# GpSimd drains its queue behind the last gather, and the second edge stage turns its masked chunks one by one

## The chip, the cores and the metric

One core of one Trainium2 chip runs the kernel. The metric is the device time of one execution in microseconds, as a median over runs. Traces come from one profiled execution, whose own time stands beside them.

## The reference, cut to what matters

Two layers of a graph network over 12,500 nodes with 128 features and 212,500 edges sorted by destination. The part that the change touches is the edge part of the second layer, and its end:

```python
h = relu(layernorm(x))
bf = exp(-128 * (dist[:, None] - muk) ** 2)
bf = ssp(bf @ W1 + b1);  bf = ssp(bf @ W2 + b2)        # ssp(x) = softplus(x) - log 2
msg = h[src] * edge_feat * bf * cut                    # 212,500 x 128
node_h = segment_prod(msg, dst, num_segments=N)        # product over the edges of a node
out = x + ssp(node_h @ W3 + b3)
```

The first layer gathers `h[src]` in the same way, adds `edge_attr`, takes the relu and sums by destination.

## The kernel before, in words

Edges are cut into batches of 512 (`B`), padded to 416 batches (`NB`). A batch is four chunks (`T` = 4) of 128 edges. Nodes are cut into 25 groups (`NG`) of 512. Each engine has its own program, written out by hand; they meet only at semaphores, and every engine takes its instructions in the order in which they are written. `pipeline` runs a stage's steps `s`, the first eight and the last ones unrolled, those between in a loop of four steps.

The program runs: a norm of all groups; the first edge stage (416 batches); the first layer's dense part over 25 groups, which writes the normalised rows to `h1_dram`; the second edge stage (416 batches); and the last dense part over 25 groups, where TensorE multiplies by `W13` (line 610), VectorE and ScalarE take turns (lines 884, 484, 486, 888), GpSimd adds (line 346) and SyncE stores (line 304). At the exit of the block (line 75 of the profile) every engine has a drain, and then all wait for each other.

In the second edge stage (`edges_1`), by batch `b`:

- GpSimd (line 315) gathers four chunks of 128 rows of `h1_dram` by `src_i` with one indirect DMA each, into one of four buffers `ga` (in the profile a part of `work`). Before batch `b` it waits until ScalarE has masked batch `b - 4`, that is, for a count of `b - 3`.
- ScalarE waits until all four have landed, and for TensorE's turn of the batch two before. It then writes each chunk twice: times `cut_start` (line 471, into `start_rows`, a part of `work`) and times `cut_rest` (line 473, into `rest_rows`, which is `message`). The two masks tell the first edge of a node from its others. At the end of the batch it raises `masked` once.
- TensorE, one step later, waits for `masked` and turns (transposes, line 493) the four chunks of `start_rows` into one bank and the four of `rest_rows` into another, and raises `h_turned`. In the same step it turns the scan of the batch before that (line 493 too), and for the batch before that one it forms the window sum (lines 593, 596, 599).
- VectorE multiplies both banks by the edges' filter (lines 867, 868), which SyncE has brought in (line 298), runs the product scan (line 872), builds the one-hot tile of another batch (line 216) and multiplies the window into `acc` (line 855).
- ScalarE copies the turned scan back (line 464).

GpSimd's list for the stage is unrolled: 1664 gathers, and behind them its 25 sums of the last part. The last batch holds 20 real edges; the other 492 are padding and gather row 0.

Of the kernel before, what the change touches and what calls it, by code (L numbers as in the profile page):

```python
# [11 lines left out]
ACT = mybir.ActivationFunctionType  # L12
AX_X = mybir.AxisListType.X

P = 128
T = 4
# [14 lines left out]
def fills(b, slot, ring, per):  # L31

    return per // ring * (b - slot) + per


def wait(engine, semaphore, count):

    if not isinstance(count, int) or count > 0:
        engine.wait_ge(semaphore, count)  # L39


def landed(n, slot, ring, per=16):

    return per * len(range(slot, n, ring))
# [16 lines left out]
def program(nc, x_rows, x_cols, src_t, dst_t, prev_t, next_t, dst_rows, base, dist_t, dist_rows,  # L61
# [13 lines left out]
    with ExitStack() as ctx:  # L75
        def sb(name, shape, dt=F32):
            return ctx.enter_context(nc.sbuf_tensor(name, shape, dt))

        def sem(name):
            return ctx.enter_context(nc.semaphore(name))  # L80
# [4 lines left out]
        def cut_up(tile, first, n, width=B):  # L85

            return [tile[:, first + i * width:first + (i + 1) * width] for i in range(n)]


        bank = [ctx.enter_context(nc.psum_tensor(f"bank{i}", [P, B], F32)) for i in range(8)]  # L90


        ident = sb("ident", [P, P])
# [16 lines left out]
        cut_rest = sb("cut_rest", [P, NC])  # L110
# [30 lines left out]
        ga = cut_up(work, 0, 4)  # L141
        start_rows, scan_rows = cut_up(work, 4 * B, 2), cut_up(work, 6 * B, 2)
        rest, rest_rows, scan = cut_up(work, 12 * B, 4), mb, fo
# [49 lines left out]
        masked, h_turned, start_done, rest_done, scanned = (sem(n) for n in (  # L193
            "masked", "h_turned", "start_done", "rest_done", "scanned"))
# [24 lines left out]
        def in_edge_order(tile):  # L219

            return tile.rearrange("f (p t) -> f t p", t=T)

        def live(s, lag, n):
            return not isinstance(s, int) or 0 <= s - lag < n
# [12 lines left out]
        def x1_of(g):  # L237
            return x1[:, g * B:(g + 1) * B]
# [71 lines left out]
        @block.gpsimd  # L310
        def _(pool):
            def gather(tiles, b, table, landed_in):

                for t in range(T):
                    pool.indirect_dma_start(  # L315
                        out=tiles(b)[:, t * P:(t + 1) * P], out_offset=None, in_=table,
                        in_offset=bass.IndirectOffsetOnAxis(ap=src_i[:, b * T + t:b * T + t + 1], axis=0)).then_inc(landed_in[b % 4], 16)

            x_flat = x_rows.rearrange("g p (t f) -> (g p t) f", t=T)
            pool.dma_start(src_i[:], src_t).then_inc(src_in, 16)  # L320
            pool.wait_ge(src_in, 16)
            for b in range(NB):
                if b == PRE:
                    pool.wait_ge(a_norm, NG)
                    for k in range(2):
                        pool.wait_ge(h0_out[k], landed(NG, k, 2))
                wait(pool, added, b - RING + 1)
                gather(lambda b: held[:, b % RING * B:(b % RING + 1) * B], b, x_flat if b < PRE else h0_dram, g0_in)
                if b >= 1:
                    pool.wait_ge(g0_in[(b - 1) % 4], fills(b - 1, (b - 1) % 4, 4, 64))  # L330
                    pool.sem_inc(rows_in, 1)  # L331
            pool.wait_ge(g0_in[(NB - 1) % 4], fills(NB - 1, (NB - 1) % 4, 4, 64))
            pool.sem_inc(rows_in, 1)

            for g in range(NG):
                pool.wait_ge(b_hid, g + 1)
                nc.gpsimd.memset(acc[:, g * B + 1:(g + 1) * B + 1], 1.0).then_inc(acc_ones, 1)
            for k in range(2):
                pool.wait_ge(h1_out[k], landed(NG, k, 2))
            for b in range(NB):  # L340
                wait(pool, masked, b - 3)
                gather(lambda b: ga[b % 4], b, h1_dram, g1_in)

            for g in range(NG):
                pool.wait_ge(c_ssp, g + 1)
                nc.gpsimd.tensor_tensor(x1_of(g), top[g % 4], x1_of(g), ALU.add).then_inc(c_sum, 1)  # L346

        @block.scalar
        def _(act):
# [37 lines left out]
            for s in range(NG + PRE + 3):  # L387
                if s == NG + 8:
                    first_bells()
                if live(s, 3, NG + PRE):  # L390
                    j, k = s - 3, (s - 3) % 2
# [46 lines left out]
            for s in range(NG + 4):  # L438
# [4 lines left out]
                if live(s, 4, NG):  # L443
                    j, k = s - 4, s % 2
# [14 lines left out]
            def edges_1(s, u):  # L459
                if live(s, 3, NB):  # L460
                    b, k = s - 3, (u - 3) % 2
                    wait(act, scan_turned, b + 1)
                    wait(act, win1, b - 1)
                    nc.scalar.activation(scan_rows[k], bank[4 + k][:], ACT.Copy).then_inc(scan_copied, 1)
                if live(s, 0, NB):
                    k = u % 2
                    wait(act, g1_in[u], fills(s, u, 4, 64))
                    wait(act, h_turned, s - 1)
                    for t in range(T):
                        act.wait_ge(cuts_ready, 1)  # L470
                        nc.scalar.activation(start_rows[k][:, t * P:(t + 1) * P], ga[u][:, t * P:(t + 1) * P], ACT.Copy,  # L471
                                             scale=cut_start[:, bass.ds(s * T + t, 1)])
                        last = nc.scalar.activation(rest_rows[k][:, t * P:(t + 1) * P], ga[u][:, t * P:(t + 1) * P], ACT.Copy,  # L473
                                                    scale=cut_rest[:, bass.ds(s * T + t, 1)])
                    last.then_inc(masked, 1)

            act.wait_ge(b_norm, NG)
            for k in range(2):
                act.wait_ge(h1_out[k], landed(NG, k, 2))
            pipeline(act, NB, 3, edges_1)  # L480

            for g in range(NG):
# [6 lines left out]
        def _(pe):  # L489

            def turn(out_bank, tile_of):
                for t in range(T):
                    last = nc.tensor.transpose(out_bank[:, t * P:(t + 1) * P], tile_of(t), ident[:])  # L493
                return last

            pe.wait_ge(first_in, FIRST)
            for s in range(NG):
                k = s % 2
                wait(pe, a_norm, s + 1)
                wait(pe, a_acc, s - 3)  # L500
                for t in range(T):
                    last = nc.tensor.transpose(in_edge_order(bank[s % 4][:])[:, t, :], mb[k][:, t * P:(t + 1) * P], ident[:])
# [5 lines left out]
            for c in range(T):  # L508
                last = nc.tensor.matmul(bank[4 + c][:, 0:CH], ones[:], bad[:, c * CH:(c + 1) * CH],
                                        start=True, stop=True)  # L510
# [45 lines left out]
            for s in range(NG + 2):  # L556
                if live(s, 0, NG):
                    k = s % 2
                    wait(pe, b_relu, s - 1)
                    nc.tensor.matmul(bank[k][:], w01[:], acc[:, s * B + 1:(s + 1) * B + 1], start=True, stop=True).then_inc(b_hid, 1)  # L560
                if live(s, 1, NG):
                    j, k = s - 1, (s - 1) % 2
# [9 lines left out]
            def edges_1(s, u):  # L572
                if live(s, 1, NB):

                    b, k = s - 1, (u - 1) % 2
                    wait(pe, masked, b + 1)
                    wait(pe, scanned, b - 1)
                    turn(bank[k], lambda t: start_rows[k][:, t * P:(t + 1) * P])
                    turn(bank[2 + k], lambda t: rest_rows[k][:, t * P:(t + 1) * P]).then_inc(h_turned, 1)
                if live(s, 2, NB):  # L580

                    b, k = s - 2, u % 2
                    wait(pe, scanned, b + 1)
                    wait(pe, scan_copied, b - 1)
                    turn(bank[4 + k], lambda t: scan[k][:, t * P:(t + 1) * P]).then_inc(scan_turned, 1)
                if live(s, 3, NB):

                    b, k = s - 3, (u - 3) % 2
                    window = bank[6][:, 0:WIDE]
                    wait(pe, hot1, b + 1)  # L590
                    wait(pe, acc1, b)

                    nc.tensor.matmul(window, ones_bf[0:1, :], ones_bf[0:1, 0:WIDE], start=True, stop=False)
                    halves = hot[k].bitcast(BF16).rearrange("p (t w two) -> p t w two", t=T, two=2)
                    for t in range(T):
                        nc.tensor.matmul(window, minus_bf[:], halves[:, t, :, 1], start=False, stop=False)
                    wait(pe, scan_copied, b + 1)
                    for t in range(T):
                        last = nc.tensor.matmul(window, scan_rows[k][:, t * P:(t + 1) * P],  # L599
                                                hot[k][:, t * WIDE:(t + 1) * WIDE], start=False, stop=(t == T - 1))  # L600
                    last.then_inc(win1, 1)

            pe.wait_ge(b_norm, NG)
            pipeline(pe, NB, 3, edges_1)


# [345 lines left out]
```

## Time and profile before

| | |
|---|---|
| three runs | 4334.01, 4333.85 and 4329.24 us (median 4333.85) |
| profiled execution, its own time | 4329.91 us |
| its span, from the first instruction to the last | 4328.1 us |
| busy in the span | TensorE 81%, VectorE 74%, ScalarE 68%, GpSimd 74% |
| mean granted TensorE clock | 0.876 of full |
| second edge stage and the last part | from 2181.7 us to the end |

A busy share is an average over stages with different limits. The clock is given as a share of the full 2.4 GHz; its two levels are 1.0 and 0.5 of it. GpSimd's busy time is the time in which it makes the gathers' descriptors; the data land later. "PEld" is TensorE's weight load, a "q" behind an engine's name its sequencer, and "L" a line of the kernel.

### The profile page before, as it was taken

The numbers are of one execution on the slowest core, as the hardware profiler recorded it, in microseconds if no ns is written. First come the engines' busy times: TensorE is split into PE (matmuls) and PEld (weight loads), VectorE is DVE, ScalarE is ACT, GpSimd is POOL, SyncE is SP. The second block draws the span as 40 slices with busy tenths as digits, with TensorE's granted clock in tenths as the row PEclk, the third lists the DMA queues.
The fourth block names the chain that finished last, engine by engine and source line by source line (L and its number), as shares of the span: only waits on it lengthen the run. The fifth ranks groups of instructions, "written<-read, shape, count | busy, mean of one in ns | idle before, by whom it ended". The sixth has DMA issues, their size and how long they took to land.

```text
span 4328.1 us, 81282 instructions
## 1 busy us (share of the span) xinstructions
PE 3495.2 (81%) x18246; PEld 2439.5 (56%) x18246; DVE 3193.7 (74%) x6016; ACT 2951.2 (68%) x6313; POOL 3197.3 (74%) x3383
## 2 busy tenths in 40 slices
PE   3899998898888888888857777777777777777776
PEld 1455554455444445454446666666666666666664
DVE  8899998888888888888765665565665665556566
ACT  7999987777777777777655555555555555555555
POOL 6777777777777777777367777777777777777776
PEclk9899999999999999999977777777777778777788
DMA  7677776666666666666533333333333333333333
GB/s 230 199 244 245 244 241 210 205 213 210 212 210 210 206 210 213 211 209 209 183 113 105 106 104 105 106 104 105 106 104 105 106 105 105 106 103 106 106 106 101
DMA packets 334534, 694.83 MB, mean 161 GB/s; under 512 B 79472, under 2 KB 80496, under 8 KB 333808
## 3 DMA queue, kind: packets, MB, share of 16 engines
q1 hardware_dynamic: 225648, 472.55, 32.6%
q0 software_dynamic: 106640, 219.17, 20.6%
q10 hardware_dynamic: 2160, 2.31, 0.2%
q14 instruction: 75, 0.61, 0.1%
q8 instruction: 11, 0.18, 0.0%
HBM read 565.01 MB, written 128.71 MB: 160 GB/s over the span
## 4 chain that ended last, share of the span: by engine, by line
POOL 57%; issue 26%; DMA 7%; DVE 6%; DVEq 2%; ACT 2%; PE 1%; POOLq 0%; SPq 0%; ACTq 0%
POOL work L315 36%; POOL held L315 20%; DMA held<-h,src_i 6%; DVE work L750 1%; DVEq L708 1%; DVE work L216 1%; DMA h<-message 1%; ACT message L369 1%; DVE message L782 1%; DVE work L787 1%; DVE stats L641 1%; ACT held L369 0%; POOL held L346 0%; DVEq L39 0%; DVE work L759 0%
## 5 line engine op out<-in xcount | busy, mean ns | idle before, releaser
L315 POOL DMA_INDIRECT work<-h,src_i x1664 | 1576.8, 948 | 520.5 <-issue 506.5
L315 POOL DMA_INDIRECT held<-h,src_i x1592 | 1502.3, 944 | 489.0 <-issue 456.0
L493 PE MATMUL bank<-ident,work 128*128 128x128 f32 x4992 | 977.4, 330 | 545.2 <-ACT message L473 544.1
L471 ACT ACTIVATE work<-work,cut_start 128x128 f32<-128x128 f32 x1664 | 648.5, 390 | 872.5 <-DMA work<-h,src_i 858.9
L493 PEld LDWEIGHTS bank<-ident,work 128*128 128x128 f32 x4992 | 724.7, 170 | 837.0 <-ACT message L473 426.4
L867 DVE TENSOR_TENSOR bank<-bank,work 128x512 f32<-128x512 f32 x416 | 290.9, 699 | 753.9 <-PE bank L493 739.0
L407 ACT ACTIVATE work<-work 128x1024 f32<-128x1024 f32 (+1 forms) x418 | 440.2, 1053 | 420.3 <-DVE work L759 418.2
L473 ACT ACTIVATE message<-work,cut_rest 128x128 f32<-128x128 f32 x1664 | 641.9, 386 | 0.0
L535 PE MATMUL bank<-work,ident 128*128 128x512 f32 x832 | 461.1, 636 | 151.7 <-DVE message L782 151.0
L527 PEld LDWEIGHTS bank<-work,message 128*128 128x128 f32 x3328 | 407.8, 191 | 301.8 <-ACT message L431 137.3
L599 PE MATMUL bank<-work 128*128 128x64 f32 x3328 | 544.7, 316 | 0.0
L872 DVE TENSOR_TENSOR_SCAN work<-work,bank 128x512 f32<-128x512 f32 x416 | 507.6, 1220 | 14.4
L759 DVE SCALAR_TENSOR_TENSOR work<-work,bank 128x1024 f32<-128x1024 f32 (+1 forms) x418 | 502.7, 1203 | 6.8 <-ACT work L414 4.3
L599 PEld LDWEIGHTS bank<-work 128*128 128x128 f32 x3328 | 499.1, 230 | 0.0
L517 PE MATMUL bank<-work,w 128*128 128x512 f32 x832 | 464.0, 641 | 41.4 <-DVE work L750 26.4
L782 DVE TENSOR_TENSOR message<-held,bank 128x512 f32<-128x512 f32 x416 | 283.8, 682 | 232.3 <-POOLq L331 212.4
L527 PE MATMUL bank<-work,message 128*128 128x64 f32 x3328 | 446.1, 277 | 7.0 <-DVE acc L768 6.0
L546 PE MATMUL bank<-work,w 128*128 128x512 f32 x832 | 429.2, 598 | 1.4 <-DVE work L754 1.4
L216 DVE TENSOR_TENSOR work<-bank,place 128x256 f32<-128x256 f32 x832 | 344.0, 413 | 62.7 <-PE bank L599 51.2
L493 PE MATMUL bank<-ident,message 128*128 128x128 f32 x1664 | 355.0, 354 | 0.0
L750 DVE SCALAR_TENSOR_TENSOR work<-bank,c11m,work 128x512 f32<-128x512 f32 x416 | 309.8, 745 | 9.4 <-issue 3.3
L754 DVE SCALAR_TENSOR_TENSOR work<-bank,c12m,work 128x512 f32<-128x512 f32 x416 | 307.7, 740 | 0.0
(97 smaller groups left out, 4075.4 us busy)
## 6 DMA issues: line engine op xcount, KB each, us to landing
work<-in_dist_rows SPq DMA_DIRECT2D x208, 512.0 KB
work<-in_edge SPq DMA_DIRECT2D x416, 256.0 KB
filtered_edges<-work SPq DMA_DIRECT2D x416, 256.0 KB
work<-filtered_edges SPq DMA_DIRECT2D x416, 256.0 KB
work<-h,src_i POOLq DMA_INDIRECT x1664
held<-h,src_i POOLq DMA_INDIRECT x1592
h<-message SPq DMA_DIRECT2D x50, 256.0 KB, 2.7
work<-in_x_rows SPq DMA_DIRECT2D x25, 256.0 KB, 4.6
```

The lines of the kernel that those rows point to most:

```text
L315: pool.indirect_dma_start(out=tiles(b)[:, t * P:(t + 1) * P], out_offset=None, in_=table, in_offset=bass.IndirectOffsetOnAxis(ap=src_i[:, ...
L407: nc.scalar.activation(z, z, ACT.Ln, bias=0.5, scale=0.5).then_inc(log_pair, 1)
L471: nc.scalar.activation(start_rows[k][:, t * P:(t + 1) * P], ga[u][:, t * P:(t + 1) * P], ACT.Copy, scale=cut_start[:, bass.ds(s * T + t, 1)])
L473: last = nc.scalar.activation(rest_rows[k][:, t * P:(t + 1) * P], ga[u][:, t * P:(t + 1) * P], ACT.Copy, scale=cut_rest[:, bass.ds(s * T + ...
L493: last = nc.tensor.transpose(out_bank[:, t * P:(t + 1) * P], tile_of(t), ident[:])
L517: nc.tensor.matmul(bank[k][:], w11[:], basis[u // 2][:, k * B:(k + 1) * B], start=True, stop=True).then_inc(z1_done, 1)
L527: last = nc.tensor.matmul(bank[6][:, 0:WIDE], mb[k][:, t * P:(t + 1) * P], hot[k][:, t * WIDE:(t + 1) * WIDE], start=(t == 0), stop=(t == ...
L535: nc.tensor.matmul(bank[5][:], ident[:], eb[r], start=True, stop=True).then_inc(e_copied, 1)
L546: nc.tensor.matmul(bank[2 + k][:], w12[:], a1[k], start=True, stop=True).then_inc(z2_done, 1)
L599: last = nc.tensor.matmul(window, scan_rows[k][:, t * P:(t + 1) * P], hot[k][:, t * WIDE:(t + 1) * WIDE], start=False, stop=(t == T - 1))
L759: V.scalar_tensor_tensor(z, z, EXP_CAP, cap_column.to_broadcast([P, z.shape[1]]), ALU.min, ALU.min).then_inc(cap_pair, 1)
L872: V.tensor_tensor_scan(scan[k], rest[r], bank[k][:], 0.0, ALU.mult, ALU.add).then_inc(scanned, 1)
```

## The change

Two edits. On GpSimd a `drain` stands behind the last gather of the second edge stage, ahead of the 25 sums. On ScalarE `masked` is raised behind each chunk's second mask, 4 times a batch, and GpSimd's wait counts in chunks. On TensorE the turn of a batch goes chunk by chunk: a wait for the chunk, its transpose from `start_rows`, its transpose from `rest_rows`; before, it was one wait, four transposes from `start_rows` and four from `rest_rows`.

```diff
             for b in range(NB):
-                wait(pool, masked, b - 3)
+                wait(pool, masked, T * (b - 3))
                 gather(lambda b: ga[b % 4], b, h1_dram, g1_in)
+            pool.drain()
...
-                        last = nc.scalar.activation(rest_rows[k][:, t * P:(t + 1) * P], ga[u][:, t * P:(t + 1) * P], ACT.Copy,
-                                                    scale=cut_rest[:, bass.ds(s * T + t, 1)])
-                    last.then_inc(masked, 1)
+                        nc.scalar.activation(rest_rows[k][:, t * P:(t + 1) * P], ga[u][:, t * P:(t + 1) * P], ACT.Copy,
+                                             scale=cut_rest[:, bass.ds(s * T + t, 1)]).then_inc(masked, 1)
...
                     b, k = s - 1, (u - 1) % 2
-                    wait(pe, masked, b + 1)
                     wait(pe, scanned, b - 1)
-                    turn(bank[k], lambda t: start_rows[k][:, t * P:(t + 1) * P])
-                    turn(bank[2 + k], lambda t: rest_rows[k][:, t * P:(t + 1) * P]).then_inc(h_turned, 1)
+                    for t in range(T):
+                        columns = slice(t * P, (t + 1) * P)
+                        wait(pe, masked, T * b + t + 1)
+                        nc.tensor.transpose(bank[k][:, columns], start_rows[k][:, columns], ident[:])
+                        last = nc.tensor.transpose(bank[2 + k][:, columns], rest_rows[k][:, columns], ident[:])
+                    last.then_inc(h_turned, 1)
```

## Rows read from the trace of the kernel before

**Rows 1.** The page's chain that ended last, by engine and by line.

```profile
POOL 57%; issue 26%; DMA 7%; DVE 6%; DVEq 2%; ACT 2%; PE 1%; POOLq 0%; SPq 0%; ACTq 0%
POOL work L315 36%; POOL held L315 20%; DMA held<-h,src_i 6%; DVE work L750 1%; DVEq L708 1%; DVE work L216 1%; DMA h<-message 1%; ACT message L369 1%; DVE message L782 1%; DVE work L787 1%; DVE stats L641 1%; ACT held L369 0%; POOL held L346 0%; DVEq L39 0%; DVE work L759 0%
```

**Rows 2.** GpSimd by line, 2300 to 4200 us: count, busy, mean ns, idle before.

```profile
L315 POOL DMA_INDIRECT work<-h,src_i x1523 | 1437.0, 944 | 464.1 <-issue 464.1
```

**Rows 3.** Waits, 2300 to 4200 us: total us, times, longest.

```profile
ACT work L471 <- DMA work<-h,src_i: 787.5, 381, 2.4
DVE bank L867 <- PE bank L493: 671.4, 367, 3.1
PE bank L493 <- ACT message L473: 473.7, 344, 2.6
...
PEld bank L593 <- issue: 100.0, 380, 0.3
```

**Rows 4.** One stretch: PE, PEld, DVE, ACT, POOL busy; clock; DMA share.

```profile
2300.00:2800.00 500.00, 375.21 (x2496) 330.24 (x2495) 300.51 (x501) 293.25 (x904) 377.93 (x401) 0.78 0.38 105
```

**Rows 5.** TensorE in order of time, two batches: start, us, what.

```profile
3006.23 0.66 PE L493 MATMUL bank<-ident,work 128*128 128x128 f32 x4 [0.54 <-ACT message L473]
...
3007.96 1.08 PE L599 MATMUL bank<-work 128*128 128x64 f32 x8
...
3016.40 1.12 PE L493 MATMUL bank<-ident,work 128*128 128x128 f32 x4 [0.46 <-ACT message L473]
...
3019.52 1.95 PE L599 MATMUL bank<-work 128*128 128x64 f32 x8
...
3021.28 1.12 PE L493 MATMUL bank<-ident,work 128*128 128x128 f32 x4
```

**Rows 6.** The chain that ended last, 4230 us to the end.

```profile
4264.32 5.09 DMA work<-h,src_i
```

**Rows 7.** All engines in order of time, from the last batch's landing.

```profile
4269.43 0.40 ACT L471 ACTIVATE work<-work,cut_start 128x128 f32<-128x128 f32 x1 [4.63 <-DMA work<-h,src_i]
...
4271.49 0.39 ACT L473 ACTIVATE message<-work,cut_rest 128x128 f32<-128x128 f32 x1
...
4271.93 1.11 PE L493 MATMUL bank<-ident,work 128*128 128x128 f32 x4 [3.19 <-ACT message L473]
...
4272.84 1.06 PE L493 MATMUL bank<-ident,message 128*128 128x128 f32 x4
...
4273.94 0.70 DVE L867 TENSOR_TENSOR bank<-bank,work 128x512 f32<-128x512 f32 x1 [4.61 <-PE bank L493]
...
4275.26 1.22 DVE L872 TENSOR_TENSOR_SCAN work<-work,bank 128x512 f32<-128x512 f32 x1
...
4276.53 0.66 PE L493 MATMUL bank<-ident,work 128*128 128x128 f32 x4 [0.48 <-DVE work L872]
```

**Rows 8.** Line 75, the exit: duration ns min/median/max, first and last start us.

```profile
L75 PEldq DRAIN  x1: 1175/1175/1175, 4312.5 to 4312.5; - x1
...
L75 POOLq DRAIN  x1: 9882/9882/9882, 4318.0 to 4318.0; - x1
...
L75 SPq DRAIN  x1: 7/7/7, 4321.6 to 4321.6; - x1
```

**Rows 9.** The same view of the start of the program.

```profile
L944 POOLq DRAIN  x1: 186/186/186, 0.3 to 0.3; - x1
```

**Rows 10.** Order of time, GpSimd's last sum.

```profile
4318.03 1.26 POOL L346 TENSOR_TENSOR held<-work,held 128x512 f32<-128x512 f32 x1 [0.18 <-DVE work L888]
```

**Rows 11.** DMA issues, 4265 us on: KB each, median us to landing.

```profile
out_cols<-held SPq DMA_DIRECT2D x25, 256.0 KB, 2.0
```

**Rows 12.** Waits of SyncE, 4319 us on.

```profile
SPq L75 <- PEq L75: 6.5, 1, 6.5
```

**Rows 13.** The last stretch, columns as in rows 4.

```profile
4321.60:4328.10 6.50, 0.00 (x0) 0.00 (x0) 0.00 (x0) 0.00 (x0) 0.00 (x0) 0.50 0.00 0
```

**Rows 14.** Waits of GpSimd, 4240 us on.

```profile
POOL held L346 <- DVE work L888: 21.7, 13, 19.6
```

## The prediction, made before the changed kernel was run

> **What bounds the kernel now.** I read five kinds of view, from the whole to the end. First the page's chain of work that ended last, by engine and by line [rows 1]: GpSimd holds over half of the span, nearly all of it on line 315, the indirect gathers, and the next share is "issue", time in which the engine waits for nothing that is shown. Second, the groups of instructions of GpSimd in the steady part of the second edge stage [rows 2]: 1523 gathers, 944 ns each, with 464.1 us idle between them, all of it "issue". So one gather costs 0.944 + 0.305 = 1.249 us, a batch of four 4.99 us, and GpSimd waits for no other engine there. Third, the waits of the same stretch, of all engines [rows 3]: ScalarE waits for the gathers' landing, VectorE waits for the turns, TensorE waits for the masks. All three stand still once per batch, behind GpSimd. Fourth, the stretch by engine [rows 4]: in 500 us TensorE is busy 75%, VectorE 60%, ScalarE 59%, at a granted clock of 0.78 of full.
>
> So the 416 batches of the stage last 416 x 4.99 us whatever TensorE does inside a batch, as long as its part stays below 4.99 us. Two batches in the order of time show how near that is [rows 5]. At the higher of its two clock levels the batch runs from 3006.23 to 3009.04, 2.8 us. At the lower one, a batch starts at 3016.40 and its last matmul ends at 3021.47, 5.07 us, a little over 4.99, and the next turn starts at once at 3021.28 without a wait. A granted clock of 0.78 is a mix of the two levels, about 56% of the time at the higher (0.5 + 0.5 x 0.56), so the mean need is about 0.56 x 2.8 + 0.44 x 5.07 = 3.8 us of 4.99.
>
> Nothing in the steady part can be won by an earlier turn. What is left are the two ends, where the pipe runs empty. There I read the chain of the last 100 us, the order of time, and, because the span goes on after the last useful instruction, the instructions of line 75, the exit of the block.
>
> **The change, part 1: turning chunk by chunk.** In the steady part I cost it at nothing: GpSimd's gathers cover it. What it adds is three more waits per batch on TensorE and the same 8 transposes in another order; ScalarE's masks, their order, and their wait for all four gathers of the batch are unchanged (only a semaphore is raised four times instead of once). GpSimd's own wait asks for the same moment, 4 x (b - 3) chunks. Queued behind the new waits on TensorE are the turn of the scan of the batch before and the window of the one before that; they would be released by the whole-batch wait now too, at the same last mask, and after it two transposes stand ahead of them instead of eight. So they come earlier, not later.
>
> The gain is in the last batch. Its last gather is issued at 4264.32 and lands 5.09 us later [rows 6]. The masks run 4269.43 to 4271.88, the eight transposes start at 4271.93, the last one ends at 4273.90, and VectorE, idle for 4.61 us, starts at 4273.94 [rows 7]. After the change six of the eight are done while the masks still come (eight masks start within 4271.49 - 4269.43, 0.29 us apart, so a pair comes every 0.59 us, and a pair of transposes takes about half of the 1.11 us of four), and two remain. At the lower clock level four start 0.91 us apart from the next four, so one start is 0.22 us behind the other and one transpose lasts 1.06 - 3 x 0.22 = 0.40: two end 0.62 us after 4271.93, at 4272.55, not 4273.90. Gain 1.35 us. Bounds: at the higher level four take 0.66 [rows 7], and two no less than half of it, 0.33, gain 1.64; if the last wait costs TensorE what a stop of "issue" costs it ahead of line 593, 100.0 us over 380 or 0.26 us [rows 3], the gain is 1.09. I take 1.35, since the rows of that very place are at the lower level. It passes on whole: VectorE's scan at 4275.26 follows its own two products, TensorE's next turn at 4276.53 follows the scan's end at 4276.48, and the scan's turn of batch 414, which now stands behind eight transposes, stands behind two. What is late next is that same chain, 1.35 us earlier.
>
> **Part 2: the drain.** The trace of before has two drains of GpSimd. At the start of the program, behind small constants and ahead of every gather, it takes 186 ns [rows 9]. At the exit of the block it is recorded from 4318.0 for 9882 ns [rows 8], so to 4327.88. GpSimd's last sum ends at 4318.03 + 1.26 = 4319.29 [rows 10], which leaves 8.59 us in which the drain waits for no instruction. SyncE's drain in the same place is 7 ns [rows 8]. What else could hold the end there? The last store is issued behind that sum, at 4319.3, and lands 2.0 us later [rows 11], SyncE's drain is at 4321.6 [rows 8], and then SyncE waits 6.5 us [rows 12]; the view names TensorE's queue as releaser, but TensorE's drain is recorded at 4312.5 for 1.2 us [rows 8] and had long been done, so it is the engine whose drain ends at 4327.88. From 4321.60 to 4328.10 no engine and no DMA does anything [rows 13]. So 6.3 us of the span (4327.88 - 4321.6) are GpSimd's drain and nothing else.
>
> What in it costs 8.59 us no row says. Between the cheap drain and the dear one lie 3328 gathers and 50 other instructions (25 memsets of an accumulator, 25 sums), and all gathers have landed 50 us before the dear one. I read it as bookkeeping for the gathers' queue, which is done at the first drain behind them. If so, the new drain takes it over: it starts behind the last gather, at 4265.27, and ends at 4265.27 + 8.59 = 4273.9, or, if it must first wait for the landing at 4269.4, at 4278.0. GpSimd is next needed when VectorE's line 888 gives it the first sum: it now stands idle 19.6 us for that [rows 14], until 4284.84, and 1.35 us less after part 1, until 4283.5. Both ends fit with 5.5 us to spare, so the work is covered; without that cover it would cost its 8.59 us on the path. Queued behind it on GpSimd are only these 25 sums, for which SyncE's stores and, four groups on, VectorE wait. The drain at the exit then costs between nothing and 0.19 us behind the last sum, which ends 2.3 us before SyncE is done. Gain: 6.3 us, and not 8.59, since the last store then sets the end. The bounds of this term: 0, if the exit's drain is as long as now, and 6.3.
>
> The Trainium skill (VectorE: DVE Perf Modes, "The DRAIN you can't avoid") says that the drains which the preamble and postamble put on all five engines take a constant 12 ns or so. For SyncE the row agrees (7 ns), for GpSimd's at the exit it does not (9882 ns). By the rule alone a drain has no price, none could be moved, and the change would give 1.35 us; that is rival B's result.
>
> **Sum.** 1.35 + 6.3 = 7.65 us. The profiled execution's own time is 4329.91 us (span 4328.1 and 1.8 around it), giving 4322.3. The three timed runs are 4334.01, 4333.85 and 4329.24: two levels some 4.5 us apart, the profiled one at the lower. The median less 7.65 is 4326.2, the mean of the four less 7.65 is 4324.1; I predict 4325.
>
> **Rivals.** A, the forecast: both gains, 4325 (4321.3 to 4326.5 by level), chance 0.64. For it: the 186 ns against 9882 ns, and a 6.5 us stretch with nothing else in it.
>
> B, the exit's drain is not shortened: its price hangs on something that comes after the gathers too (the 25 sums, or a fixed price at the end of a program), or it is paid anew at each drain. For it: the cheap drain has no sum ahead of it either, so the rows do not separate sums from gathers. Against it: sums of 1.27 us each leave nothing outstanding, 25 of them are few beside 3328 gathers. Result: 1.35 us faster, 4332.5; 0.27. A drain shortened in part lies between A and B.
>
> C, slower: the early drain is not covered. It decides once the drain lasts longer than 18.2 us (4265.27 to 4283.5); at the end gaining 7.65 us it would have to last over 25.9 us for a loss, and with B's end over 19.6 us. No row shows a GpSimd instruction or drain longer than 9.88 us. With a drain of 30 us and a dear exit as well the time is 4333.85 + 30 - 19.6 = 4344; 0.03.
>
> D, slower: TensorE becomes the bound. If each of the three further waits costs it the 0.26 us of an "issue" stop and they are not hidden in ScalarE's pace, a batch at the lower clock level takes 5.07 + 0.79 = 5.86 us, 0.87 over GpSimd's 4.99. Were the clock at the lower level throughout, that is 416 x 0.87 = 362 us, 4696. It decides from 4.99 us per batch on, and at the present mix the need is 3.8 + 0.79 = 4.6. Against it too: the transposes move into ScalarE's 2.45 us of masks, where TensorE idles today. 0.03.
>
> The remaining 0.03 is for the change doing nothing, the turn's gain lost again in the 25 last groups.
>
> **How the numbers follow.** Executions of this kernel differ by 0.1% and its measurement tells from no change what is over 0.2%, 8.7 us. A is 7.65 us, just within it, and with a median that falls on either level between 7.65 and some 12 us faster: about half of A counts as faster, 0.33, plus 0.02 of B; same 0.60; slower 0.05 from C and D. The range reaches from the lower level with the highest gain (6.3 + 1.64; 4329.24 - 7.94 = 4321.3, and somewhat under for scatter) to B at the median: 4320.5 to 4332.5. That leaves out C, D, and B above the median.
>
> **What would show it.** In the profile after: a GpSimd drain record behind the last gather, of 8 to 13 us; the exit's drain ending some 0.2 us behind the last sum; SyncE's wait at line 75 gone; the span ending 0.2 us behind SyncE. VectorE's line 867 in the last batch starting 0.7 us behind the last mask instead of 2.06. Gathers still 4.99 us a batch, idle only on "issue". The prediction is wrong if the exit's drain is still 9 us (B), or if GpSimd waits for masks in the steady part (D).

## The result, and the profile after

The changed kernel takes 4327.23 us in the median of 22 runs, the kernel before 4334.02 us in 22 runs beside it. The ratio is 0.9986, with a 95% interval of 0.998 to 0.9991: by it 6.1 us faster, between 3.9 and 8.7; the two medians differ by 6.8. The predicted change of 7.65 us lies in that interval, the median in the stated range. The profiled execution took 4327.90 us, its span 4326.1, only 2.0 us less than the profiled one of before.

The exit of the block, line 75, in the same view as [rows 8], and the drain behind the last gather (line 343 now):

```profile
L75 PEldq DRAIN  x1: 1175/1175/1175, 4316.8 to 4316.8; - x1
...
L75 POOLq DRAIN  x1: 1372/1372/1372, 4322.3 to 4322.3; - x1
...
L75 SPq DRAIN  x1: 7/7/7, 4325.9 to 4325.9; - x1
```

```profile
L343 POOLq DRAIN  x1: 23547/23547/23547, 4252.8 to 4252.8; - x1
```

The exit's drain is 1.37 us long, and 1.3 of that is the last sum, for which it waits: it ends 0.07 us behind it. SyncE's last wait ahead of the exit (line 308) is for the landing of the last store, and from its drain to the end of the span 0.2 us are left, where SyncE stood 6.5 us before [rows 12]:

```profile
SPq L308 <- DMA out_cols<-held: 1.6, 1, 1.6
SPq L75 <- PEq L75: 0.2, 1, 0.2
```

The new drain is recorded for 23.5 us, but most of that is no price: GpSimd's sequencer reaches it at 4252.8, while the last twelve gathers are still in the engine's queue. What counts is where it ends, 4252.77 + 23.55 = 4276.32, against the end of the last gather. The order of time of GpSimd:

```profile
4266.80 0.95 POOL L315 DMA_INDIRECT work<-h,src_i  x1 [0.30 <-issue]
4289.14 1.27 POOL L347 TENSOR_TENSOR held<-work,held 128x512 f32<-128x512 f32 x1 [21.39 <-DVE work L891]
```

4276.32 - 4267.75 = 8.57 us, with 12.8 us to spare before the first sum, and that sum waits for VectorE, not for the drain.

The turn in the last batch, all engines in order of time, against [rows 7]:

```profile
4273.56 0.39 ACT L474 ACTIVATE message<-work,cut_rest 128x128 f32<-128x128 f32 x1
...
4273.99 0.47 PE L580 MATMUL bank<-ident,work 128*128 128x128 f32 x1
...
4274.26 0.42 PE L581 MATMUL bank<-ident,message 128*128 128x128 f32 x1
...
4274.72 0.70 DVE L870 TENSOR_TENSOR bank<-bank,work 128x512 f32<-128x512 f32 x1 [3.25 <-PE bank L581]
```

VectorE starts 0.77 us behind the last mask (4273.56 + 0.39), where it was 2.06 us. That is a gain of 1.29 us. The profiles of the experiments below bear it out. The same distance is 0.77 to 0.78 us in four more with chunks in the last batch (the changed kernel again, the chunked turn alone, in the last batch alone, the drain without cover). It is 2.05 to 2.12 us in three more with one wait (the kernel before again, the drain alone, one wait in the new order).

GpSimd in the steady part, against [rows 2], and the first 500 us by engine, against [rows 4]:

```profile
L315 POOL DMA_INDIRECT work<-h,src_i x1522 | 1437.5, 944 | 463.7 <-issue 463.7
```

```profile
2300.00:2800.00 500.00, 449.06 (x2510) 345.13 (x2511) 302.68 (x502) 292.78 (x900) 378.12 (x401) 0.69 0.38 105
```

The pace of the gathers is the same, and GpSimd waits for nobody. But TensorE, with the same 2500 matmuls, is busy 449 us of 500 and not 375, at a granted clock of 0.69 and not 0.78. It costs nothing there. Every timed execution shows this: the mean clock of the whole span is 0.82 to 0.84 in all of them with the chunked turn in every batch, and 0.87 to 0.88 in all without it or with it in the last batch alone. Where the two profiles differ against the forecast is behind the last batch. From VectorE's first product there to GpSimd's first sum, columns as in rows 4:

```profile
4274.72:4289.14 14.42, 13.51 (x56) 9.29 (x54) 5.84 (x11) 3.26 (x6) 0.00 (x1) 0.58 0.01 2
```

It is 14.42 us at a clock of 0.58; before, from 4273.94 to 4284.84, 10.90 us. The difference of the two spans in full, from the starts of the same instructions in both: the second stage begins 1.1 us later, its gathers take 1.4 us longer, the last one lands 0.4 us sooner, the turn gives 1.3, the stretch behind it takes 3.5 more, the sums take the same, the exit gives 6.3: +1.1 + 1.4 - 0.4 - 1.3 + 3.5 - 6.3 = -2.0. Is the 3.5 the change's doing? That was the first question for the chip.

### The profile page after: what moved, and what is told of

Same layout as the page of the kernel before. It is cut to its first block, busy times and chain, and to the rows that moved or that the text cites. A ratio compares the mean times of both kernels' runs of the same rounds, so it can differ in the third digit from the quotient of the medians.

```text
span 4326.1 us, 82091 instructions
## 1 busy us (share of the span) xinstructions
PE 3799.2 (88%) x18246; PEld 2491.1 (58%) x18246; DVE 3199.8 (74%) x6016; ACT 2953.3 (68%) x6313; POOL 3200.5 (74%) x3383
## 4 chain that ended last, share of the span: by engine, by line
POOL 55%; issue 25%; DMA 8%; DVE 6%; ACT 2%; DVEq 2%; PE 1%; POOLq 0%; SPq 0%; ACTq 0%
POOL work L315 36%; POOL held L315 19%; DMA held<-h,src_i 7%; DVE work L753 2%; DVEq L711 1%; DMA h<-message 1%; DVE work L216 1%; ACT message L370 1%; DVE message L785 1%; DVE work L790 1%; ACT held L370 1%; DVEq L39 0%; POOL held L347 0%; DVEq L799 0%; DVE work L762 0%
## 5 line engine op out<-in xcount | busy, mean ns | idle before, releaser
L580 PE MATMUL bank<-ident,work 128*128 128x128 f32 x1664 | 671.1, 403 | 242.1 <-ACT message L474 160.6
L493 PEld LDWEIGHTS bank<-ident,work 128*128 128x128 f32 x3328 | 536.7, 179 | 233.1 <-DVE work L790 175.1
L493 PE MATMUL bank<-ident,work 128*128 128x128 f32 x3328 | 658.3, 334 | 0.5 <-DVE work L875 0.5
L602 PE MATMUL bank<-work 128*128 128x64 f32 x3328 | 623.7, 349 | 0.0
L580 PEld LDWEIGHTS bank<-ident,work 128*128 128x128 f32 x1664 | 307.2, 185 | 534.3 <-ACT message L474 490.2
L581 PE MATMUL bank<-ident,message 128*128 128x128 f32 x1664 | 609.4, 366 | 0.0
L602 PEld LDWEIGHTS bank<-work 128*128 128x128 f32 x3328 | 573.7, 259 | 0.0
L875 DVE TENSOR_TENSOR_SCAN work<-work,bank 128x512 f32<-128x512 f32 x416 | 507.5, 1220 | 14.4
```

The lines of the kernel that those rows point to most:

```text
L580: nc.tensor.transpose(bank[k][:, columns], start_rows[k][:, columns], ident[:])
L581: last = nc.tensor.transpose(bank[2 + k][:, columns], rest_rows[k][:, columns], ident[:])
L875: V.tensor_tensor_scan(scan[k], rest[r], bank[k][:], 0.0, ALU.mult, ALU.add).then_inc(scanned, 1)
```

## The experiments

**The drain alone.** The kernel before with one line more:

```diff
                 gather(lambda b: ga[b % 4], b, h1_dram, g1_in)
+            pool.drain()
```

> The kernel before with the drain alone. My theory (two independent parts: the exit's drain is worth 6.3 us, and the turning in chunks gives 1.3 us at the last batch but costs some 3.5 us more there since TensorE's clock sits at its lower level in the tail): 6.3 us faster than before, granted clock 0.78 in the steady part as before, tail from VectorE's first product to the first sum 10.9 us. Rival (the two parts act together, or the run-to-run levels made the profile after look slow): the same 6.3 us, but the chunked turn alone is then faster than before too.

4325.12 us (11 runs) against 4332.04, ratio 0.998 (0.9971 to 0.9989): by it 8.7 us faster, by the medians 6.9. The interval of 4.8 to 12.6 us holds 6.3. Its exit:

```profile
L75 POOLq DRAIN  x1: 1367/1367/1367, 4319.8 to 4319.8; - x1
```

Steady clock 0.77 to 0.78. But the stretch behind the last batch took 14.69 us here, without any chunked turn:

```profile
4271.90:4286.59 14.69, 13.77 (x55) 9.52 (x54) 5.75 (x11) 3.13 (x6) 0.00 (x0) 0.54 0.01 2
```

So the theory that the chunked turn costs 3.5 us there was in doubt at once.

**The chunked turn alone.** The changed kernel without its drain:

```diff
-            pool.drain()
```

> The changed kernel without its drain, so the chunked turn alone. My theory: between no change and 2.5 us slower than before (1.3 gained behind the last mask, up to 3.5 lost by the lower clock in the tail), the exit's drain recorded with some 9.9 us again, clock 0.70 in the steady part. Rival, by the prediction: 1.35 us faster, the low clock of the tail a chance of the one profile.

4329.14 us (11 runs), ratio 0.9993 (0.9984 to 1.0002): 3.0 us faster, not clear of nothing. The exit's drain is back, and the turn's effect on the clock is there without the drain:

```profile
L75 POOLq DRAIN  x1: 9883/9883/9883, 4317.2 to 4317.2; - x1
```

```profile
2300.00:2800.00 500.00, 452.47 (x2514) 346.48 (x2512) 302.94 (x502) 292.70 (x900) 378.08 (x401) 0.68 0.38 105
```

The drain carries nearly all of the gain. The sign of the turn's part fits 1.3 us faster and speaks against a loss of 2.5; a size of 1.3 us the runs cannot show.

**Chunk by chunk in the last batch alone.** On TensorE:

```diff
                     wait(pe, scanned, b - 1)
+                    if isinstance(b, int) and b == NB - 1:
...
+                    else:
+                        wait(pe, masked, T * b + T)
+                        turn(bank[k], ...)
+                        last = turn(bank[2 + k], ...)
                     last.then_inc(h_turned, 1)
```

> The changed kernel, but TensorE turns chunk by chunk in the last batch alone; for all other batches it waits for the whole batch and turns as before. The drain stays. My theory: the steady clock goes back to 0.78, the tail runs mostly at the higher level, both gains are kept: 7.6 us faster than before and 1 to 3 us faster than the changed kernel. Rival (the clock of the tail is not set by what the stage did before): the same as the changed kernel.

4325.12 us, ratio 0.9985 (0.9976 to 0.9994). The steady part is as before the change (375 us busy, clock 0.78), and the tail ran at the lower level all the same, 14.68 us:

```profile
2300.00:2800.00 500.00, 374.80 (x2499) 329.28 (x2499) 300.30 (x501) 293.16 (x903) 378.10 (x401) 0.78 0.38 105
```

```profile
4272.35:4287.03 14.68, 13.77 (x54) 9.47 (x53) 5.67 (x10) 3.13 (x6) 0.00 (x0) 0.50 0.01 2
```

My theory fell: what the stage does does not decide the level behind it. In time the kernel is not told apart from the changed one.

**One wait, the new order of transposes.**

```diff
+                    wait(pe, masked, T * b + T)
                     for t in range(T):
                         columns = slice(t * P, (t + 1) * P)
-                        wait(pe, masked, T * b + t + 1)
```

> The changed kernel, but one wait for all four chunks stands ahead of the eight transposes; their new order (start, rest, start, rest) stays. Theory 1 (the clock fell because TensorE's work is spread over the time of the masks): steady clock 0.78 again, time as with the drain alone, 6.3 us faster than before. Theory 2 (the order of the transposes makes it): steady clock 0.70 and TensorE busy 89% as in the changed kernel.

4326.07 us, ratio 0.9989 (0.998 to 0.9998), and in the steady part:

```profile
2300.00:2800.00 500.00, 379.15 (x2503) 333.82 (x2502) 300.57 (x500) 292.53 (x900) 377.78 (x402) 0.77 0.38 105
```

Theory 1 holds: with the order of the change but one wait the clock is that of before. It is the spreading over the masks that lowers it, not the order.

**The changed kernel and the kernel before, once more each.**

> The changed kernel once more, for a second profile and times beside the others. The stretch from VectorE's first product of the last batch to GpSimd's first sum took 14.4 to 14.7 us in five profiles of kernels with and without the change and 10.9 us in the one profile of before. If the level of the clock there is chance, this one may show either; if the chunked turn set it, 14.4 again. Time 6 us below before.

> The kernel before once more, for a second profile. The exit's drain is recorded with 9.9 us again and 8.6 us lie behind the last sum. The stretch from VectorE's first product of the last batch to the first sum is 10.9 or 14.4 to 14.7 us; seen with the change at either length, it is chance and not the change's.

The changed kernel took 4322.77 us (11 runs) against 4332.51, ratio 0.998 (0.9971 to 0.9989). The stretch behind the last batch, first in the changed kernel, then in the kernel before:

```profile
4270.60:4281.48 10.88, 9.21 (x56) 5.90 (x54) 5.74 (x11) 3.29 (x6) 0.00 (x0) 0.95 0.01 2
```

```profile
4269.24:4283.93 14.69, 13.78 (x55) 9.53 (x54) 5.76 (x11) 3.13 (x6) 0.00 (x1) 0.53 0.01 2
```

The lengths have changed sides. Before and after, each kernel shows both 10.9 us (clock 0.95 to 0.96) and 14.4 to 14.7 us (0.53 to 0.58). Over nine profiles with the old padding the stretch is short in two of the four with the chunked turn in every batch, and in one of the five others. So nothing ties the 3.5 us to the change. What sets the level there the runs do not say. One profile against one profile could not have measured a change of 7 us.

**The drain without cover.** It stands ahead of the thirteenth sum:

```diff
-            pool.drain()
...
                 pool.wait_ge(c_ssp, g + 1)
+                if g == 12:
+                    pool.drain()
```

> The changed kernel with the drain moved from behind the last gather to ahead of the thirteenth of the 25 sums. My theory: the price is that of the first drain behind the gathers wherever it stands, 8.6 us, and there nothing covers it, since GpSimd is due every 2.8 us for two sums: the last part grows by some 7 to 8.6 us, the exit's drain stays short, and the time is 7 to 8.6 us above the changed kernel, about that of the kernel before. Rival (the price has to do with the wait for the end of the program): the drain in the middle is under 1 us and the exit's is 8.6 us.

4333.22 us (10 runs), ratio 1.0004 (0.9995 to 1.0013) to the kernel before: the gain is gone, and it is 10.5 us above the changed kernel measured beside it (4322.77), or 6.0 above its first 22 runs (4327.23), with some 4 us of uncertainty on either ratio. The drain, and GpSimd's waits behind the last gather:

```profile
L347 POOLq DRAIN  x1: 8562/8562/8562, 4299.3 to 4299.3; - x1
```

```profile
POOL held L348 <- DVE work L892: 19.5, 8, 18.3
POOL held L348 <- issue: 8.8, 1, 8.8
```

One gap of 8.8 us, which the view calls "issue", since it knows no instruction that would end it. From the first sum's start to the last's it is 40.58 us and not 33.21: of the 8.56 us 7.4 stay on the path, which the difference of the times allows. The exit's drain is 1.37 us again. So the price is paid once, wherever the first drain behind the gathers stands, and the cover is what the change wins by.

**What the price hangs on.** First seven drains more at seven places (two in a row behind batch 39, one at the end of the first edge stage, then behind batches 0, 20 and 119 of the second):

```diff
+                if b == 39:
+                    pool.drain()
+                    pool.drain()
...
+            pool.drain()
             for g in range(NG):
                 pool.wait_ge(b_hid, g + 1)
...
                 gather(lambda b: ga[b % 4], b, h1_dram, g1_in)
+                if b in (0, 20, 119):
+                    pool.drain()
```

> The changed kernel with seven more drains on GpSimd, read by when each ends against the gather ahead of it: in the first edge stage two in a row behind batch 39 (160 gathers since the start) and one at the stage's end (1504 further), in the second behind batches 0, 20 and 119 (4, 80 and 396 gathers) and the usual one (1184). My theory, bookkeeping per gather: the price grows with the gathers since the last drain, 2.6 ns each from 8.57 us over 3328, so 0.4, 0, 3.9, 0, 0.2, 1.0 and 3.0 us. Rival, a fixed price of the first drain behind any gather: 8.6 us each time, and about nothing only for the second of the two in a row.

From the last gather's end to the drain's end: 5.96 us for 160 gathers since the last drain, 0.05 for the second in a row, 8.24 for 1504, 1.79 for 4, 6.59 for 80, 6.91 for 396, 5.91 for 1184. Both theories fell. Some of it is a wait for what is in flight, so the next two kernels separate that. (The drain behind 1504 gathers shows it already: it stands behind a wait for the landing, so of its 8.24 us 4.27 are that landing, and the drain's own record is 3.97 us.)

```profile
L338 POOLq DRAIN  x1: 3967/3967/3967, 2106.3 to 2106.3; - x1
```

They have 16 drains in the second stage at doubling distances, in the one as they are and in the other behind a wait for the landing.

```diff
+                if b in (0, 1, 3, 7, 15, 31, 63, 127, 255, 256, 258, 262, 270, 286, 318, 382):
+                    pool.wait_ge(g1_in[b % 4], fills(b, b % 4, 4, 64))     # in the second kernel only
+                    pool.drain()
```

> The changed kernel with 16 more drains in the second edge stage, behind 4, 4, 8, 16, 32, 64, 128, 256, 512 gathers since the one before, and then again 4, 8, 16, 32, 64, 128, 256. The prices so far, from the end of the last gather to the drain's end, are 1.8 us for 4 gathers, 6.0 for 160, 6.6 for 80, 6.9 for 396, 5.9 for 1184, 8.2 for 1504 and 8.6 for 3328: neither a fixed price nor one per gather. Theory 1, a price that grows with the gathers up to a full ring and then depends on where in the ring it stands: it rises with the gathers up to some tens and stays between 5.9 and 8.6 above, and the second sweep gives the same as the first. Theory 2, mostly a wait for what is in flight: about the same price of 2 to 4 us for every small count.

> The same drains, each behind a wait for the landing of the last gather, so nothing is in flight when it starts. Theory 1: the drain itself, from the landing on, costs next to nothing for 4 gathers and still several us for many; from the last gather's end to its end it is no shorter than without the wait. Theory 2: a few tenths of a us at every count, as all was wait.

Without the wait, from the last gather's end: 1.8, 2.0, 3.4, 3.0, 5.3, 2.7, 4.0, 7.9 us for 4, 8, 16, 32, 64, 128, 256, 512 gathers, and in the second sweep 1.8, 2.0, 2.4, 2.9, 5.3, 2.6, 4.0. With it the record's length is the price itself. Drains behind 1668 (all of the first stage and four), then 4, 8, 16, 32, 64 and 128 gathers:

```profile
L345 POOLq DRAIN  x1: 8888/8888/8888, 2193.5 to 2193.5; - x1
...
L345 POOLq DRAIN  x1: 369/369/369, 2209.4 to 2209.4; - x1
...
L345 POOLq DRAIN  x1: 691/691/691, 2221.8 to 2221.8; - x1
...
L345 POOLq DRAIN  x1: 1344/1344/1344, 2244.7 to 2244.7; - x1
...
L345 POOLq DRAIN  x1: 2651/2651/2651, 2288.1 to 2288.1; - x1
...
L345 POOLq DRAIN  x1: 5264/5264/5264, 2372.6 to 2372.6; - x1
...
L345 POOLq DRAIN  x1: 1997/1997/1997, 2539.6 to 2539.6; - x1
```

4 to 64 gathers lie on a line: 0.082 us each and 0.04 more. 128 fall off it, to the price of 24, and 256 (3.96 us) and 512 (7.88 us) to those of 48 and 96. That is theory 1 with a sharper form: n gathers cost what n less a multiple of 104 costs. The last kernel steps through the neighbourhood, each drain behind the landing:

```diff
+            pool.drain()
             for b in range(NB):
...
+                if b in (25, 52, 80, 109, 139, 170, 202, 235, 287, 341):
+                    pool.wait_ge(g1_in[b % 4], fills(b, b % 4, 4, 64))
+                    pool.drain()
```

> The changed kernel with a drain ahead of the second edge stage and drains in it behind 104, 108, 112, 116, 120, 124, 128, 132, 208 and 216 gathers since the one before, each behind the wait for its landing. With everything landed the drains so far took 0.36, 0.69, 1.34, 2.65 and 5.26 us for 4, 8, 16, 32 and 64 gathers, 0.082 us each and 0.04 more, and 2.00, 3.96 and 7.88 us for 128, 256 and 512, which is that of 24, 48 and 96; the 3328 of the whole kernel cost that of 104, 1668 that of 108. Theory: the gathers are counted until the count comes above some number between 108 and 128, then 104 are taken off at once while the gathers run on. Then 104 and 108 cost 8.56 and 8.89 us, 128 and 132 2.0 and 2.3 us, 208 8.56 us again, and the step between 112 and 124 shows the number. Rival, plain remainder by 104: 104 and 208 cost 0.04 us and 108 costs 0.36.

Behind 104, 108, 112 gathers (start and length, from the chain that ended last), then behind 116, 120 and 128 (the view of the line):

```profile
2322.22 8.54 POOLq L346
2467.48 8.86 POOLq L346
2618.12 9.18 POOLq L346
```

```profile
L346 POOLq DRAIN  x1: 1017/1017/1017, 2774.0 to 2774.0; - x1
...
L346 POOLq DRAIN  x1: 1344/1344/1344, 2926.8 to 2926.8; - x1
...
L346 POOLq DRAIN  x1: 1997/1997/1997, 3248.3 to 3248.3; - x1
```

The theory fits and the plain remainder falls: 208 cost 8.53 us and 216 cost 9.18. One rule fits every drain that stood behind its landing, the one behind 1504 gathers (3.97 us, that of 48) too: the price is 0.04 us and 0.082 us for each gather still on the books. They pile up to somewhere from 112 to 115; past that the price is that of 104 fewer, at no cost that the pace shows. No record shows the 104 being taken off; only the drains' lengths do. The 3328 gathers of this kernel are 32 times 104 and leave 104 on the books: 104 x 0.082 + 0.04 = 8.57 us, the 8.59 of [rows 8, 10]. A drain with gathers still in flight can take longer than the rule, as those of 160 and 1184 did (5.96 and 5.91 us, where it gives 4.6 and 3.3 us). What the 104 are inside the chip the runs do not say. The four kernels with many drains were timed once each, at 4345 to 4406 us, and are read for their drains alone.

**Padding spread over many rows.** The last-batch kernel, with the 492 padding edges gathering rows 0, 25, 50, ... instead of all row 0 (their results are not used):

```diff
     srcp = padded(src, edges, 0)
+    srcp[n_edges:] = np.arange(0, 25 * (edges - n_edges), 25)
```

> The last-batch kernel, and the 492 padding edges gather 492 different rows instead of all row 0. The last gather lands 4.7 to 5.3 us after its start in all profiles so far, in the batch before that 2.6 us. If the one row that all ask for makes it late, it lands after some 2.6 us, 2.4 us earlier, and the end of the first edge stage gains as much: 4 to 5 us below the last-batch kernel. Rival (it is late as it is the last, with no gather behind it to push it on): no change against the last-batch kernel.

4320.85 us (7 runs) against 4332.51, ratio 0.997 (0.9959 to 0.9982): the fastest of all medians. GpSimd's last gather and ScalarE's first mask behind it:

```profile
4264.83 0.94 POOL L315 DMA_INDIRECT work<-h,src_i  x1 [0.30 <-issue]
```

```profile
4267.39 0.40 ACT L472 ACTIVATE work<-work,cut_start 128x128 f32<-128x128 f32 x1 [2.00 <-DMA work<-h,src_i]
```

2.56 us from the one to the other, where it was 5.1 [rows 6, 7]. At the end of the first edge stage the landing takes 2.75 us and not 5.01 (the last-batch kernel's). Two landings, 2.5 + 2.3 = 4.8 us. Against the last-batch kernel the medians differ by 4.3 us, the ratios' intervals overlap, and the two were timed at different times; the landing is shown, the time only points the same way.

## Why the prediction was right

The exit's drain, 6.3 us: right in size. Behind the last sum the span went on for 8.8 us (4319.3 to 4328.1) and goes on for 2.5 (4323.6 to 4326.1), 6.3 less; the further profiles show 8.8 us again without an earlier drain and 2.5 with one. And now the last store's landing sets the end, as the step said. The drain alone was faster on the chip by an interval that holds this term.

The early drain takes 8.59 us: measured 8.57 from the last gather's end. Of the two ends that the step left open, 4273.9 or 4278.0, the first holds, shifted with the stage: the landing at 4271.5 lies inside the 8.57 us and adds nothing. The cover held, and when it was taken away 7.4 us came back.

"Bookkeeping for the gathers' queue, done at the first drain behind them": right in that the price comes from the gathers and is paid once; what is done in that time no run shows. My later reading of it as so much per gather of the whole count was wrong, and so was a fixed price; here it is 0.082 us for each of the last 104. The prediction did not need the law, since it priced the drain by its own row and moved it past no gather.

The turn, 1.35 us: 1.28 to 1.29 measured, in one place of each trace; the last two transposes end 0.69 us after they start and not 0.62. In the total it is too small for the runs.

The steady part at nothing: right as to time. The step held TensorE's mix of levels for fixed, "at the present mix the need is 3.8 + 0.79 = 4.6 us", and there it missed: the clock fell from 0.78 to 0.69. TensorE was then busy 4.48 us of 4.99 (449 of 500; before, 3.75), so the cover was thinner than forecast. That this comes near D's 4.6 is luck: D charged three stops of 0.26 us, and what came was a lower clock. The clock does not account for all of it (375 x 0.78 / 0.69 is 424, an estimate); where the other 25 us of 500 come from is open. D did not come about, nor did rival C, with 12.8 us to spare, and 9.8 in the second profile, where the stretch behind the last batch is the short one. One reading behind this step was off too: at the lower level a batch's first turn and the next one's start 3021.28 - 3016.40 = 4.88 us apart, under 4.99; the 5.07 takes in 0.19 us in which the next batch already runs. Rival B fell with the first row of line 75: 25 sums lie between the two drains and cost nothing. With it falls, for GpSimd behind gathers, the rule of the Trainium skill (VectorE: DVE Perf Modes, "The DRAIN you can't avoid") that such drains take a constant 12 ns or so: here GpSimd's took 8.59 us behind its last sum. Behind a drained queue it takes 0.07 us.

The two levels of the runs: wrong. The sum took three timed runs for two levels 4.5 us apart; the 22 runs of the kernel before lie from 4327.95 to 4338.29 with no gap above 1.5 us between neighbours. The forecast of 4325 leaned on the low ones and came out 2.2 us under the median, while the change itself, 7.65, lies 0.9 over the medians' 6.8. The clock behind the last batch is one source of the spread, with 10.9 and 14.4 to 14.7 us seen in each kernel, and 13.0 (clock 0.74) in the profile with spread padding. It is not all of it, since the two profiled executions of the kernel before, with 10.9 and 14.7 us there, took 4329.91 and 4329.04 us in all.

## What to carry to other kernels

An engine whose last instruction is long past can still set the end: look at the exit's drains, and at what the span does behind the last useful instruction. A drain of GpSimd behind indirect gathers has a price that is paid once; put it where GpSimd has nothing to do for some 9 us, and check that it ends before its next instruction is due. With another number of gathers there is less or more to win: the drain costs 1.0 us behind 116 and 9.2 behind 112, and at the exit here only what goes beyond the last store's 2.3 us counts. A change worth a thousandth is measured by many runs and by the distances between neighbouring instructions in one trace, not by the difference of two spans.

## What the runs showed of the hardware that was not expected

- The price of GpSimd's drain, with all its gathers landed, is a sawtooth in the number of gathers since the last one: 0.37 us for 4, 5.26 for 64, 9.18 for 112, 1.02 for 116.
- TensorE's clock can fall when its work is begun earlier and in pieces: for the same matmuls it is 0.75 to 0.78 with one wait per batch and 0.68 to 0.70 with four, and TensorE is busy 4.48 us of the batch's 4.99 and not 3.75.
- The last of four gathers that ask for one and the same row nearly throughout lands 4.7 to 5.3 us after its start; with different rows it takes 2.6 us. One such gather by itself was not measured.
